# A fused attention and feed-forward block on one core: the first four slots, the transposes and the last output banks rearranged

## The edit

In the head, the first mixed input xn0 is normalized on ACT instead of DVE, between other ACT work, with a shift that POOL computes; it is transposed into another bank, and the transposes of unit 0's mixed input stand in front of the rotary heads. One filler matmul is taken out. Slots 0 to 3 have orders of their own on every engine: slot 0 is written out, and statistics of units 3 and 4 (and of two more units) stand behind the outputs. The scaling of wf and the centring of bo go from ACT to POOL. The transposes of unit u + 2 stand in front of (in slot 1 behind) the output projection of slot u, instead of unit u + 1's behind the scores of slot u. The last unit's output has one bank for each tile, with the normalization cut into a pair of tiles and two single tiles.

```diff
--- before.py
+++ after.py
...
         setup_pool, idle_ready, heads_built = sem("setup_pool"), sem("idle_ready"), sem("heads_built")
-        ln1b_ready, wf_ready = sem("ln1b_ready"), sem("wf_ready")
...
-                if u:
-                    store(u - 1)
                 if u < final:
                     copy_kv(u)
+                if u:
+                    store(u - 1)
...
+            pool.wait_ge(rstd_ready, 1)
+            pool.wait_ge(minus0_ready, 1)
+            pool.tensor_tensor(shift0[:], minus0[:], rstd[0][:, 0, :], ALU.mult).then_inc(shift0_ready, 1)
...
             rstds(1)
             half_ratios(1)
             ratios(1)
+
+            pool.wait_ge(qT_ready, 1)
             steps(0)
-            pool.wait_ge(mix_ready, 2)
             low_queries(0, step_ready, 1)
+            pool.wait_ge(w_rest_loaded, 16)
+            pool.tensor_scalar(wf[:], w[:, W_F:W_F + D], 0.5, None, ALU.mult).then_inc(wf_ready, 1)
             squares(0)
+            pool.wait_ge(means_ready, 2)
+            pool.tensor_scalar(bo[:], row[:, R_BO:R_BO + D], bo_sum[:, 0:1], None, ALU.add
+                               ).then_inc(bo_ready, 1)
+            residuals(0)
             rotary_inputs(1)
             steps(1)
-
             rstds(2)
             shifts(2)
             half_ratios(2)
             ratios(2)
-            residuals(0)
+            pool.wait_ge(qT_ready, 2)
             rests(0)
-            rstds(3)
+            low_queries(1, rest_ready, 1)
 
             for u in range(1, units):
-                rstd3s(u - 1)
-                low_queries(u, rstd3_ready, u)
-                if u + 2 < units:
+                if u == 1:
+
+                    squares(1)
+                    rstd3s(0)
+                    rotary_inputs(2)
+                    rstds(3)
+                    shifts(3)
+                    half_ratios(3)
+                    ratios(3)
+                    pool.wait_ge(qT_ready, 3)
+                    steps(2)
+                    residuals(1)
+                    rstds(4)
+                elif u in (2, 3):
                     shifts(u + 2)
                     half_ratios(u + 2)
                     ratios(u + 2)
-                squares(u)
-                if u + 1 < units:
+                    squares(u)
+                    rstd3s(u - 1)
+                    rotary_inputs(u + 1)
                     steps(u + 1)
-                    rotary_inputs(u + 1)
-                if u + 3 < units:
+                    residuals(u)
                     rstds(u + 3)
...
-            for h in range(2):
-                half = slice(h * HT, (h + 1) * HT)
-                pool.wait_ge(var3_ready, final + h + 1)
-                pool.tensor_tensor(rstd3[:, half], var3[:, half], mhalf[:, 0, half], ALU.pow
+                    low_queries(u + 1, rest_ready, u + 1)
+
+            pool.wait_ge(ffn_ready, units)
+            pool.wait_ge(xb_ready, units)
+            pool.wait_ge(y_ready, NT * final)
+            pool.tensor_tensor(rest[:, 0:HT * D], ffn[:, 0:HT * D],
+                               xb[:, 0:HT, :].rearrange("p t d -> p (t d)"), ALU.add).then_inc(rest_ready, 1)
+            for i, (first, end) in enumerate(((0, HT), (HT, HT + 1), (HT + 1, NT))):
+                pool.wait_ge(var3_ready, final + i + 1)
+                pool.tensor_tensor(rstd3[:, first:end], var3[:, first:end], mhalf[:, 0, first:end], ALU.pow
                                    ).then_inc(rstd3_ready, 1)
...
+            stats(1, range(0, HT))
             low_part(0)
-            stats(1)
+            stats(1, range(HT, NT))
             variances(1)
...
-            normalize_mixed()
-            normalize(1)
+            transposed_mixed()
+            normalize(1, range(0, HT))
             flip_ratios(1)
-            transposed_mixed()
-            linear_keys(0, (0, 1, 2))
+            linear_keys(0, range(0, 2))
             mix(0)
+            normalize(1, range(HT, NT))
+            linear_keys(0, range(2, P // BLOCK))
+
+            output_means()
+            low_part(1)
+            low_kv(0)
+            rescale(1)
+            stats(2)
+            variances(2)
+            gate(0)
+            feed_forward(0)
+            mix(1)
+            flip_ratios(2)
+            linear_keys(1)
+
+            for u in range(1, units):
+                if u == 1:
+                    out_stats(0)
+                    low_part(2)
+                    out_scale(0)
+                    stats(3)
+                    variances(3)
+                    rescale(2)
+                    low_kv(1)
+                    output(0)
+                elif u in (2, 3):
+                    low_part(u + 1)
+                    out_stats(u - 1)
+                    rescale(u + 1)
+                    out_scale(u - 1)
+                    low_kv(u)
+                    output(u - 1)
                 else:
-                    out_norm(u - 1)
-                    linear_keys(u, (0, 1, 2, 3))
+                    out_stats(u - 1)
+                    out_scale(u - 1)
                     if u + 1 < units:
                         low_part(u + 1)
                         rescale(u + 1)
                     output(u - 1)
                     low_kv(u)
-                    if u + 2 < units:
-                        flip_ratios(u + 2)
-                    if u + 3 < units:
+                if u + 2 < units:
+                    flip_ratios(u + 2)
+                if u <= 3:
+                    gate(u)
+                    stats(u + 3)
+                    variances(u + 3)
+                    mix(u + 1)
+                elif u < final:
+                    if u < units - 3:
                         stats(u + 3)
                         variances(u + 3)
-                if u + 1 < units:
                     mix(u + 1)
                     gate(u)
-                    if u == 0:
-                        flip_ratios(2)
+                if u < final:
                     feed_forward(u)
-                    if u == 0:
-                        stats(3)
-                        variances(3)
+                    linear_keys(u + 1)
...
             dve.wait_ge(ffn_ready, u + 1)
             dve.wait_ge(xb_ready, u + 1)
             dve.wait_ge(y_ready, NT * u)
-            dve.tensor_tensor(rest[:], ffn[:], xb[:].rearrange("p t d -> p (t d)"), ALU.add
-                              ).then_inc(rest_ready, 1)
...
+            dve.wait_ge(rstd3_ready, u)
+            last_variances(0, HT)
+            last_scale(ps[:, 3:5, 0:D], HT)
+            last_variances(HT, HT + 1)
+            last_scale(p_last[HT].unsqueeze(1), 1)
+            last_variances(HT + 1, NT)
             if u >= 2:
                 dve.wait_ge(y_stored[u % 2], 16 * (u // 2))
-            for t in range(NT):
-                if t % HT == 0:
-                    dve.wait_ge(rstd3_ready, u + t // HT + 1)
-                    dve.wait_ge(o1_ready, u + t // HT + 1)
-                    dve.wait_ge(rest_ready, u + 1)
+            dve.wait_ge(rest_ready, u + 1)
+            dve.wait_ge(rstd3_ready, u + 1)
+            dve.wait_ge(o1_ready, u + 1)
+            for t in range(HT):
+                normalized(u, t)
+            last_scale(p_last[HT + 1].unsqueeze(1), 1)
+            dve.wait_ge(last_rest_ready, 1)
+            for t in range(HT, NT):
+                dve.wait_ge(rstd3_ready, u + t)
+                dve.wait_ge(o1_ready, u + t)
                 normalized(u, t)
...
+            def normalize_mixed(tiles):
+                act.wait_ge(shift0_ready, 1)
+                for t in tiles:
+                    act.activation(xn0[:, t, :], X[0][:, t, :], ACT.Identity, bias=shift0[:, t:t + 1],
+                                   scale=rstd[0][:, 0, t:t + 1]).then_inc(xn_ready, 1)
...
+            def last_output_bias(u):
+
+                act.wait_ge(g_ready, EC * (u + 1))
+                act.wait_ge(kr_ready, u + 1)
+                act.activation(ps[:, 3:5, 0:D], bo[:].unsqueeze(1).to_broadcast([P, HT, D]), ACT.Identity
+                               ).then_inc(obias_ready, 1)
+                act.wait_ge(y_ready, NT * u)
+                act.activation(p_last[HT], bo[:], ACT.Identity).then_inc(obias_ready, 1)
+                act.wait_ge(kv_ready, NB * EC * (u + 1))
+                act.activation(p_last[HT + 1], bo[:], ACT.Identity).then_inc(obias_ready, 1)
...
-            act.wait_ge(row_ready, 1)
-            value_biases(0)
+            normalize_mixed(range(0, HT))
             act.wait_ge(pbias_ready, 1)
             silu_qk(0)
-            silu_gate(0)
+            normalize_mixed(range(HT, NT))
+            act.wait_ge(row_ready, 1)
+            value_biases(0, 0)
+            value_biases(0, 1)
+            silu_gate(0, 0)
             move_heads(0)
+            silu_gate(0, 1)
             high_queries(0)
 
...
+            silu_values(0)
+            copy_queries(0)
+            scores_relu(0)
+            scores_square(0)
+            high_part(1)
+            high_kv(0)
```

(169 more changed lines are left out.)

84 lines of the change are left out of this document (37 added, 47 removed).

## The program it belongs to

```python
xn = layernorm(x)
x + attn(xn) + ffn(xn)

# attn(xn)
y = ln(xn, ln1_w, ln1_b)
qk = silu(y @ Wqk.T + bqk);  v = silu(y @ Wv.T + bv);  gate = silu(y @ Wg.T + bg)
quad_q, lin_q, quad_k, lin_k = rope(qk * gamma[i] + beta[i])        # i = 0..3
# groups of 64 tokens:
quad_out = relu(quad_q @ quad_k.T / 64 + bias)**2 @ v
lin_out = lin_q @ (lin_k.T @ v / 256)                               # whole sequence
ln((gate * (quad_out + lin_out)) @ Wo.T + bo, ln2_w, ln2_b)

# ffn(xn); prev is xn shifted by one token
xr = mu_r * xn + (1 - mu_r) * prev;  xk = mu_k * xn + (1 - mu_k) * prev
sigmoid(xr @ W_r.T) * (relu(xk @ W_k.T)**2 @ W_v.T)
```

## Baseline

| | before |
|---|---|
| median of 3 runs | 125.59 us (125.08 to 125.67) |
| profiled execution, its own time | 124.87 us |
| profiled execution, span | 123.1 us |
| PE / PEld busy | 114.3 us (93%) / 93.3 us (76%) |
| DVE / ACT / POOL busy | 102.5 us (83%) / 95.8 us (78%) / 86.3 us (70%) |
| granted TensorE clock, mean | 0.99 |
| chain that ended last, by engine | PE 69%, DVE 15%, issue 5%, DMA 4% |

### Its profile

One profiled execution on the slowest core, in us unless ns is written; L12 is line 12 of the kernel. 1 busy time (PEld: TensorE's weight loads), 2 busy tenths in 40 slices (PEclk: granted clock), 3 DMA queues, 4 the chain that ended last, 5 costly groups with the idle time before them and its releaser, 6 DMA issues.

```text
span 123.1 us, 3014 instructions
## 1 busy us (share of the span) xinstructions
PE 114.3 (93%) x933; PEld 93.3 (76%) x933; DVE 102.5 (83%) x357; ACT 95.8 (78%) x210; POOL 86.3 (70%) x101
## 2 busy tenths in 40 slices
PE   6998969999898999999999999999999999999930
PEld 2555856897696977897888978897889778988930
DVE  0878899999999699969999799969976998688681
ACT  0657967989899688997899779979898887867540
POOL 5566548699997778796969698868954675459140
PEclk9999999999999999999999999999999999999995
DMA  3953521003331311223032303210212003000203
GB/s 118 280 113 127 169 77 38 21 0 87 108 115 35 112 45 48 67 82 110 0 107 87 110 3 107 64 41 11 80 35 83 21 0 107 5 21 18 70 3 88
DMA packets 12546, 8.65 MB, mean 70 GB/s; under 512 B 2193, under 2 KB 10898, under 8 KB 12530
## 3 DMA queue, kind: packets, MB, share of 16 engines
q1 hardware_dynamic: 11008, 7.26, 20.2%
q10 hardware_dynamic: 1522, 1.20, 3.7%
HBM read 5.36 MB, written 2.11 MB: 61 GB/s over the span
## 4 chain that ended last, share of the span: by engine, by line
PE 69%; DVE 15%; issue 5%; DMA 4%; POOL 2%; ACT 1%; SPq 1%; DVEq 0%; POOLq 0%
PE ps L1104 11%; PE ps L1068 9%; PE ps L1091 4%; PE ps L1037 4%; PE ps L1047 4%; PE ps L931 4%; PE ps L975 4%; PE ps L1004 3%; PE ps L1029 3%; PE ps L971 3%; PE ps L978 3%; PE ps L976 3%; PE ps L1059 3%; DVE st L449 3%; DMA Q<-ratio_rows 3%
## 5 line engine op out<-in xcount | busy, mean ns | idle before, releaser
L307 POOL TENSOR_TENSOR rstd<-var,mhalf 128x8 f32<-128x8 f32 x7 | 14.5, 2070 | 5.6 <-DVE var L478 5.6
L1104 PE MATMUL ps<-wo,gated 128*128 128x128 f32 x128 | 16.2, 279 | 0.5 <-DVE gated L572 0.5
L1068 PEld LDWEIGHTS ps<-a,v 128*128 128x128 f32 x128 | 15.5, 192 | 0.8 <-issue 0.2
L1104 PEld LDWEIGHTS ps<-wo,gated 128*128 128x128 f32 x128 | 14.9, 191 | 1.2 <-issue 0.7
L1068 PE MATMUL ps<-a,v 128*128 128x128 f32 x128 | 15.7, 276 | 0.0
L572 DVE TENSOR_TENSOR gated<-ps,g 128x256 f32<-128x256 f32 x32 | 11.3, 416 | 2.8 <-PE ps L1081 2.7
L781 ACT ACTIVATE v<-ps 128x512 f32<-128x512 f32 x16 | 9.3, 592 | 5.2 <-PE ps L1016 4.5
L364 POOL TENSOR_TENSOR xb<-X,row 128x512 f32<-128x512 f32 x8 | 10.2, 1273 | 2.6 <-DVE xr L538 2.6
L385 POOL TENSOR_TENSOR rstd<-var,mhalf 128x4 f32<-128x4 f32 x7 | 7.1, 1019 | 6.8 <-DVE var L593 6.8
L378 POOL TENSOR_TENSOR rest<-ffn,xb 128x512 f32<-128x512 f32 x7 | 9.0, 1279 | 3.8 <-DVE ffn L580 3.1
L355 POOL TENSOR_TENSOR lqs<-qb,lqs 32x512 fp32r<-32x512 f32 x8 | 10.1, 1264 | 2.1 <-DVE xr L538 1.5
(11 more groups left out here) (110 smaller groups left out, 320.2 us busy)
## 6 DMA issues: line engine op xcount, KB each, us to landing
X<-in_x SPq DMA_DIRECT2D x7, 256.0 KB, 3.9
Q<-ratio_rows SPq DMA_DIRECT2D x7, 256.0 KB, 3.1
out_y<-Y SPq DMA_DIRECT2D x7, 256.0 KB, 2.2
lqs<-lqs ACTq DMA_DIRECT2D x8, 64.0 KB, 2.1
ratio_rows<-qT SPq DMA_DIRECT2D x28, 0.5 KB
kvs<-kvs SPq DMA_DIRECT2D x7, 64.0 KB, 2.0
w<-in_weights SPq DMA_DIRECT2D x1, 320.0 KB, 9.5
w<-in_weights SPq DMA_DIRECT2D x1, 288.0 KB, 3.0
```

Source lines behind the costliest of these rows:

```text
L307: pool.tensor_tensor(rstd[n % 2][:], var[n % 2][:], mhalf[:], ALU.pow).then_inc(rstd_ready, 1)
L1068: pe.matmul(p_att[:, c, tile(t)], v[:, t, c * P:(c + 1) * P], a2[:, t, :], start=(t == 0), stop=False, skip_group_check=True)
L1104: last = pe.matmul(banks[h][:, tile(t)], gated[:, c, tile(t)], wo[:, c, :], start=False, stop=(c == EC - 1), skip_group_check=True)
```

## Forecast, written ahead of the run

The prediction took TensorE to bound the kernel; a net 1.4 us from the head and slots 0 and 1 plus 0.3 us from the tail made 1.7 us, from 125.59 to 123.9 us, range 122.6 to 125.8.

## Measured

Slower: a run takes 1.2% more time than it did.

The change made the kernel slower: 127.01 us (median, 126.58 to 127.46) against 125.59 us, a ratio of 1.012 with a 95% interval of 1.007 to 1.017, or 1.42 us.

A forecast was written before the change was run, and what follows sets the result against it.

The forecast's parts named there:

- the part from slot 2 on: TensorE's timeline from slot 2 on, 13.21 us a slot without waits: can gain nothing, since its matmuls stay as they are.
- the net 1.4 us: Head and slots 0 and 1, together 2.81 us longer than two full slots: a net gain of 1.4 us.
- 1.10 us of wait: TensorE's wait for unit 0's mixed input xk should go, with xk coming an estimated 1.5 us sooner.
- half of slot 1's excess of 1.29 us: Slot 1: about half comes back, as linear keys move earlier and unit 3's statistics no longer precede the output.
- 0.5 us of slip: Head: four more ACT tiles, 1.96 us, do not all fit idle time, so first scores slip an estimated 0.5 us.
- The tail: End of kernel: last inverse root for a single tile, final normalizations starting two at a time; worth 0.3 us.
- The way named for a slower kernel: Slots 2 to 5: TensorE waits for ACT's normalization, 0.6 us a slot, ending at 127.7 us; slower by over 0.5%: 0.16.

## Afterwards

### Why the prediction was wrong

The forecast was 1.7 us faster, 123.9 us in a range of 122.6 to 125.8; the kernel became 1.42 us slower, 127.01 us.

**The main cause of the measured outcome** is the change of order between slots 3 and 4. In slots 1 to 3 the new order puts statistics and mixing behind the gate on VectorE, so VectorE ends such a slot 1.6 us into the next; slots 2 and 3 then open with the low part that TensorE needs first. Slot 4 goes over to another order, close to that of the kernel before, and opens with the output statistics, 2.0 us of work, ahead of that low part. Slot 4 takes 14.64 us where the kernel before takes 13.21 us, 1.43 us more, as much as the whole loss of 1.42 us; the 0.94 us that slot 1 grew by are balanced by 1.00 us gained in the head, slot 6, the tail and elsewhere. With the new order kept up to slot 5, the first that has no statistics to take, slot 4 takes 13.24 us and the kernel 125.86 us, 1.15 us less (the kernel before took 125.41 us beside it). With the other order begun at slot 2, the loss appears in slot 2 (14.62 us) and slot 4 is at 13.11 us.

**The step that failed first** is the sentence that the part from slot 2 on can gain nothing because its matmuls are unchanged. It did gain next to nothing (slot 5 took 13.11 us instead of 13.19), but it was entered as zero, though it could lose, and it lost 1.43 us in slot 4. That TensorE showed no waits there in the kernel before only said that VectorE and POOL were in time in that order. The diff changed both engines' orders in these slots and changed them again at slot 4, and this seam between the two orders was not looked at.

**The second failed step** is the net 1.4 us taken from the head and slots 0 and 1. The terms that the prediction names for it, 1.10 us of wait and half of slot 1's excess of 1.29 us less 0.5 us of slip, come to 1.25 us. Its mechanism was right in slot 0: xk, the mixed input, came early and the wait of 1.10 us for it disappeared. The scores of unit 0 did not slip by 0.5 us; counted from the end of the warm-up they came 0.36 us earlier. But slot 0 stayed at 14.81 us (14.73 before), since other waits took the place: 0.47 us for the linear keys lk and 0.48 us for Z, the input of the rotary heads, in the trace. Part of that is shown: with POOL's first low-queries subtraction held back until VectorE had normalized unit 1, the wait for lk went and slot 0 took 14.22 us; the median was 126.50 us instead of 127.01 us. In the kernel before another wait, for the mix, had kept the two apart. Holding back that subtraction and keeping the new order to slot 5 together gave 125.53 us, level with the kernel before (125.41 us beside it).

Slot 1 did not lose half of its excess but grew from 14.50 to 15.44 us. The linear keys did move, and TensorE's wait of 0.60 us for them in the kernel before is gone. The other half of the reason was misread from the diff: unit 3's statistics, which in the kernel before were done at the end of slot 0, now stand in slot 1 behind unit 0's output statistics but still ahead of its final normalization, and ahead of the rescaling (xnT) and of kv's low part (33.98 to 35.60 us in the trace); the description of the change, by which they stand behind the outputs, holds for units 4 to 6 and not for unit 3. One extra set of transposes, 0.44 us in the chain of waits, belongs to the 0.94 us and is given back in slot 6 (12.82 against 13.20 us). The other half microsecond was not isolated. The trace shows a wait of 0.31 us for kv's low part, which in VectorE's list follows a rescaling that waits for its ratios' DMA until 35.81 us, and one of 0.53 us for the gate (0.52 us before). In front of that gate VectorE stands still for POOL's ratios of unit 3 (VectorE's timeline, both waits):

```profile
35.81 0.69 DVE L565 TENSOR_TENSOR xnT<-ps,Q 128x512 f32<-128x512 f32 x1 [0.20 <-DMA Q<-ratio_rows]
...
39.85 0.21 DVE L552 STREAM_TRANSPOSE qT<-q 128x32 f32<-128x32 f32 x1 [0.91 <-POOL q L337]
```

VectorE's negation of four means also took 1.25 us beside POOL just before that slot. No run took any of these away, so what slot 1 lost stays open.

**The tail** was expected to give 0.3 us and gave 0.13 us, which the scatter of that stretch (13.54 to 13.87 us in six traces with the same last two slots) does not let one tell from nothing. A root for a single tile costs 0.55 us against 0.70 us for two tiles, so the three pieces took 1.74 us where two had taken 1.40 us (0.71 and 0.69 us).

**The way named for a slower kernel**, TensorE waiting in slots 2 to 5 for ACT's normalization in front of the output, did not occur: no such wait shows, and slots 2 and 3 took 13.16 and 13.26 us with the transposes there. That its figure, 127.7 us, lies near the measured 127.01 us is chance.

### What to carry to other kernels

When a pipelined loop has two orders for its slots, look at the seam: what the last slot of one order leaves unfinished must not stand in front of what the next slot's bottleneck needs first. An engine without waits in the profile is in time only for the order that was profiled, so a reordering is costed by the deadline of each handover, and a stretch that can't gain is not entered as zero. A seam is best put where the late engine ends its list in time. Behind slot 5, where VectorE ended 0.1 us into the next slot, it cost nothing that shows; behind slot 3, at 1.6 us, it cost 1.43 us; behind slot 6, at 0.46 us into a last slot that has no projections to fill TensorE, 0.95 us. Here the lists of two engines were linked: giving slot 4 the other opening on VectorE alone left it at 14.90 us, since POOL came late in turn.

### What the runs showed of the hardware that was not expected

VectorE's normalization of a 128x128 tile took 0.34 us in seven of its eight places and 1.29 us where POOL's subtraction had started 0.2 us before; that tile ended 0.08 us after POOL's 1.41 us, and with POOL held back two tiles took 0.60 us together. A negation of means on four elements per partition took 1.25 us beside POOL instead of 0.16 us, and ended with it (timeline of VectorE and POOL, kernel after):

```profile
23.58 1.28 POOL L351 TENSOR_TENSOR Z<-s,cst 64x512 f32<-64x512 f32 x1
23.63 1.25 DVE L529 TENSOR_SCALAR minus<-mv 128x4 f32<-128x4 f32 x1
```

The Trainium skill, page "SBUF — State Buffer", section "Who interferes with whom", says that VectorE and GpSimd share a port pair under an exclusive lock. The traces here agree, since the held-up instruction waits for the other's end rather than running slower in proportion. Not every VectorE instruction is held up: the rescaling at 20.99 us took its usual 0.69 us beside POOL's square (20.76 to 21.80 us).

The 13 warm-up matmuls, the same in every kernel, took between 4.59 and 5.73 us in the profiled executions, though the windows of these stretches list a granted clock of 1.00. The end of the warm-up therefore differs by up to 1.1 us between single executions, and most of that is passed on: in six of the seven profiled executions with the new head the scores of unit 0 came 7.98 to 8.00 us after it, in the seventh, where they waited for a DMA, 8.28 us. The distances between slots are the better measure.
